# Slot feed-forward: second product in two column halves, its outputs kept in SBUF and turned by one 32x32 block transpose, combine in two row tiles of 64

## The diff under test

The second product of a slot is done in two halves of 96 columns, and the two halves go to different quarters of the output partitions: a quarter (32 partitions) holds 32 batch rows of one slot's column half, and four such pieces (of r and j) lie beside each other in one PSUM bank. VectorE adds the bias and keeps all groups in `y2` in SBUF, which four DMAs fill with the biases (repeated for the 32 batch rows) at the start of the stage. After the last group one VectorE instruction turns every 32x32 block, so that the slots of a column half stand on 64 partitions, in ring buffer 2. `combine` does two products of 64 rows and 96 columns for each sequence, in two row tiles and two PSUM banks. The table `ytab` and the transfers to and from it are gone. The order of the slots is changed to match (in the host's layout and in the order in which dispatch reads `dT`).

```diff
--- before.py
+++ after.py
@@ -36,6 +36,14 @@
 HG = 128 // HPAD
 NG = NH // HG
 TB = T // HPAD
+
+
+def slot_rows():
+
+    rows = np.arange(NS)
+    par, rest = rows // SH, rows % SH
+    gr, r, j = rest // 4, rest // 2 % 2, rest % 2
+    return SH * r + SC * gr + 2 * j + par
 
 
 def head_at(r, s):
@@ -692,7 +700,8 @@
         g.yT = sb("yT", [128, KQ, SH, B])
         g.combT = sb("combT", [128, B, T])
         dispatch(nc, A, g)
-        g.y2 = sb("y2", [128, B, D])
+        g.y2 = sb("y2", [128, SH, HALF])
+        g.y2T = g.ring[2][:, 0:B * HALF].rearrange("p (b d) -> p b d", b=B)
         slot_ffn(nc, A, g)
         combine(nc, A, g)
 
@@ -941,7 +950,8 @@
                     for k in range(KQ):
                         for r in range(2):
                             mm = pe.matmul(b_y[64 * r:64 * r + 64, b, k, :], u[:, q * CH + b, 64 * k:64 * k + 64],
-                                           dT[:, i, b, SH * r:SH * (r + 1)], start=True, stop=True,
+                                           dT[:, i, b, :].rearrange("p (q g two j) -> p two g j q", q=2, two=2, j=2)[:, r],
+                                           start=True, stop=True,
                                            tile_position=(0, 64 * r))
                 mm.then_inc(s_yp, 1)
 
@@ -965,34 +975,20 @@
         hid = sb("hid", [128, 2, F])
         hT = sb("hT", [128, 2, NCK, 128])
         b1 = sb("b1", [128, NGR, NCK, SC])
-        y2g = sb("y2g", [128, 2, 2, D])
-        b2 = sb("b2", [2 * NS, D])
-        s_b2w = sem("b2w")
+        s_y2T = sem("y2T")
         s_b1, s_b2, s_h1, s_hid_a, s_hid_v, s_hTp, s_hb, s_gelu, s_y2p, s_y2s = (
             sem(n) for n in ("b1", "b2", "h1", "hid_a", "hid_v", "hTp", "hb", "gelu", "y2p", "y2s"))
-        s_y2 = sem("y2")
-        s_put = [sem(f"put_{i}") for i in range(2)]
         b_h = [[g.ps[:, 2 * n + r, 0:N2] for r in range(2)] for n in range(2)]
         b_hT = [g.ps[:, 4 + q, :] for q in range(3)]
-        b_y = [g.ps[:, 7, r * D:(r + 1) * D] for r in range(2)]
+        b_y = g.ps[:, 7, 0:2 * D].rearrange("p (m d) -> p m d", m=4)
         block = ctx.enter_context(nc.Block())
 
         @block.sync
         def _(sp):
             sp.dma_start(b1[:, :, :, :], A["slot_b1"].rearrange("p (g k c) -> p g k c", g=NGR, k=NCK)).then_inc(s_b1, 16)
-            sp.dma_start(b2[NS:2 * NS, :], A["fc2_b"]).then_inc(s_b2, 16)
-            by_group = A["ytab"].rearrange("(r s) b d -> s b r d", r=2)
-
-            def put(gr):
-                sp.wait_ge(s_y2s, gr + 1)
-                sp.dma_start(by_group[SC * gr:SC * gr + SC].rearrange("c b r d -> (c b) r d"),
-                             y2g[:, gr % 2, :, :]).then_inc(s_put[gr % 2], 16)
-
-            def fetch(gr):
-                sp.wait_ge(s_put[gr % 2], 16 * (gr // 2 + 1))
-                for r in range(2):
-                    s0 = SH * r + SC * gr
-                    sp.dma_start(g.y2[s0:s0 + SC, :, :], A["ytab"][s0:s0 + SC, :, :]).then_inc(s_y2, 16)
+            for quad in range(4):
+                sp.dma_start(g.y2[32 * quad:32 * quad + 32, :, :], A["fc2_b"][quad].unsqueeze(0).broadcast_to(
+                    [B, SH, HALF])).then_inc(s_b2, 16)
 
             for u in range(NU, NGR * PER):
                 gr, part = ORDER[u - NU]
@@ -1001,22 +997,6 @@
                 else:
                     sp.wait_ge(s_y2p, 2 * gr + part - 1)
                 load_unit(sp, A, g, u)
-                if part == PER - 1:
-                    put(gr)
-                    if gr >= 1:
-                        fetch(gr - 1)
-            put(NGR - 2)
-            fetch(NGR - 3)
-            fetch(NGR - 2)
-            put(NGR - 1)
-            fetch(NGR - 1)
-            sp.wait_ge(s_y2, 32 * NGR)
-
-        @block.gpsimd
-        def _(pool):
-            pool.wait_ge(s_b2, 16)
-            pool.tensor_copy(g.y2[NS:2 * NS, :, :], b2[NS:2 * NS, :].unsqueeze(1).broadcast_to([NS, B, D])).then_inc(s_b2w, 1)
-            pool.wait_ge(s_b2w, 1)
 
         @block.scalar
         def _(act):
@@ -1060,17 +1040,19 @@
 
             def y_copy(gr):
                 v.wait_ge(s_y2p, 2 * gr + 2)
-                if gr >= 2:
-                    v.wait_ge(s_put[gr % 2], 16 * (gr // 2))
-                v.tensor_copy(y2g[:, gr % 2, :, :], g.ps[:, 7, 0:2 * D].rearrange("p (r d) -> p r d", r=2)).then_inc(s_y2s, 1)
+                rows = g.y2[:, 4 * gr:4 * gr + 4, :]
+                v.tensor_tensor(rows, b_y, rows, ALU.add).then_inc(s_y2s, 1)
 
             v.wait_ge(s_b1, 16)
+            v.wait_ge(s_b2, 4 * 16)
             evacuate(0)
             for gr in range(NGR):
                 add_bias(gr)
                 if gr + 1 < NGR:
                     evacuate(gr + 1)
                 y_copy(gr)
+            v.wait_ge(s_y2s, NGR)
+            v.transpose(g.y2T.rearrange("p b d -> p d b"), g.y2[:, :, :].rearrange("p s d -> p d s")).then_inc(s_y2T, 1)
 
         @block.tensor
         def _(pe):
@@ -1111,10 +1093,14 @@
                     pe.wait_ge(s_gelu, 3 * gr + 2 + r)
                     if gr >= 1:
                         pe.wait_ge(s_y2s, gr)
-                    for k in range(FC):
-                        for c in range(SC):
-                            mm = pe.matmul(b_y[r][B * c:B * (c + 1), :], hT[:, gr % 2, FC * r + k, B * c:B * (c + 1)],
-                                           w2[:, c, k, :], start=(k == 0), stop=(k == FC - 1), tile_position=(0, B * c))
+                    for j in range(2):
+                        for k in range(FC):
+                            for quad in range(4):
+                                c, half = 2 * j + quad % 2, quad // 2
+                                mm = pe.matmul(b_y[32 * quad:32 * quad + 32, 2 * r + j, :],
+                                               hT[:, gr % 2, FC * r + k, B * c:B * (c + 1)],
+                                               w2[:, c, k, half * HALF:(half + 1) * HALF], start=(k == 0),
+                                               stop=(k == FC - 1), tile_position=(0, 32 * quad))
                     mm.then_inc(s_y2p, 1)
 
             first(0)
@@ -1127,7 +1113,7 @@
 
 def combine(nc, A, g):
 
-    NB = 8
+    NB = 4
     with ExitStack() as ctx:
         def sem(name):
             return g.phase_sem("c_" + name)
@@ -1140,14 +1126,19 @@
             for b in range(B):
                 if b >= NB:
                     pe.wait_ge(s_res, b - NB + 1)
-                pe.matmul(g.ps[0:T, b % NB, 0:D], g.combT[:, b, :], g.y2[:, b, :], start=True, stop=True).then_inc(s_mm, 1)
+                for half in range(2):
+                    rows = slice(NS * half, NS * half + NS)
+                    mm = pe.matmul(g.ps[0:T, 2 * (b % NB) + half, 0:HALF], g.combT[rows, b, :], g.y2T[rows, b, :],
+                                   start=True, stop=True, tile_position=(NS * half, 0))
+                mm.then_inc(s_mm, 1)
 
         @block.vector
         def _(v):
             for b in range(B + 1):
                 if b < B:
                     v.wait_ge(s_mm, b + 1)
-                    v.tensor_tensor(g.h[:, b, :], g.ps[0:T, b % NB, 0:D], g.h[:, b, :], ALU.add).then_inc(s_res, 1)
+                    two = g.h[:, b, :].rearrange("p (two d) -> p two d", two=2)
+                    v.tensor_tensor(two, g.ps[0:T, 2 * (b % NB):2 * (b % NB) + 2, 0:HALF], two, ALU.add).then_inc(s_res, 1)
                 if b >= 1:
                     v.wait_ge(s_res, b)
                     v.bn_stats(g.stats[:, b - 1, :], g.h[:, b - 1, :]).then_inc(s_st, 1)
@@ -1861,8 +1852,9 @@
         "a0_wv": np.concatenate([a["L0_attn_Wv"], a["L0_attn_bv"][None]], 0),
         "a0_bo": a["L0_attn_bo"],
     }
-    q.update({"norm_w": a["L0_ffn_norm_weight"], "slots": a["L0_ffn_slots"], "slot_scale": a["L0_ffn_scale"],
-              "fc2_b": a["L0_ffn_fc2_bias"]})
+    rows = slot_rows()
+    q.update({"norm_w": a["L0_ffn_norm_weight"], "slots": a["L0_ffn_slots"][rows], "slot_scale": a["L0_ffn_scale"][rows],
+              "fc2_b": a["L0_ffn_fc2_bias"][rows].reshape(2, SH, 2, HALF).transpose(2, 0, 1, 3).reshape(4, SH, HALF)})
     w1 = a["L0_ffn_fc1_weight"].reshape(2, NGR, 2, 2, KQ, 64, F)
     q["slot_w1"] = w1.transpose(1, 2, 0, 5, 3, 4, 6).reshape(2 * NGR, 128, UNIT)
     w2 = a["L0_ffn_fc2_weight"].reshape(2, NGR, SC, FC, 128, D)
@@ -1900,7 +1892,6 @@
          for k, v in arrays.items()}
 
     A["out"] = nc.dram_tensor("out_h", (NTOK + 128, D), F32, kind="ExternalOutput").ap()
-    A["ytab"] = nc.dram_tensor("ytab", (NS, B, D), F32, kind="Internal").ap()
     A["xtab"] = nc.dram_tensor("xtab", (NTOK + 128, DX), F32, kind="Internal").ap()
     return A
```

## The computation

```python
def _L0_ffn_ref(x, slots, scale, fc1_weight, fc1_bias, fc2_weight, fc2_bias, norm_weight):
    ...
    dispatch_w = jax.nn.softmax(logits, axis=-1)
    combine_w = jax.nn.softmax(logits, axis=-2)
    y = jnp.einsum('btd,bst->bsd', xn, dispatch_w)
    y = jnp.einsum('sio,bsi->bso', fc1_weight, y) + fc1_bias
    y = jax.nn.gelu(y, approximate=False)
    y = jnp.einsum('sio,bsi->bso', fc2_weight, y) + fc2_bias
    out = jnp.einsum('bsd,bst->btd', y, combine_w)
    return out
...
h = h + _L0_ffn_ref(_layernorm(h, axis=-1), ...)
h = h + _L1_attn_ref(_layernorm(h, axis=-1), L1_attn_Wq, L1_attn_Wk, L1_attn_Wv)
h = h + _L1_ffn_ref(_layernorm(h, axis=-1), L1_ffn_Wr, L1_ffn_W1, L1_ffn_b1, L1_ffn_W2, L1_ffn_b2)
```

## Where the time went without the edit

| | before |
|---|---|
| median of 3 runs | 1052.59 us (1038.08 to 1054.64) |
| the profiled execution, its own time | 1037.26 us |
| the profiled execution, span | 1035.4 us |
| mean granted TensorE clock in it | 0.859 of full speed |
| PE, share of the span busy | 77% |
| DVE, share of the span busy | 55% |
| ACT, share of the span busy | 41% |
| read from and written to HBM | 105.82 and 12.71 MB |

### One profiled run, no edit

How to read it: one execution, slowest core, us unless ns; L and a number is a source line. 1 busy time by engine, 2 the same in 40 slices (tenths; PEclk the granted TensorE clock), 3 DMA queues, 4 the chain that set the end, 5 groups by cost and what they waited for, 6 DMA issues and landing times. The chain is left out here.

```text
span 1035.4 us, 22524 instructions
## 1 busy us (share of the span) xinstructions
PE 796.6 (77%) x7540; PEld 656.9 (63%) x7541; DVE 570.2 (55%) x1423; ACT 425.8 (41%) x1022; POOL 323.4 (31%) x326
## 2 busy tenths in 40 slices
PE   3499999998799754445524988892459999999994
PEld 2378888886687432222322766671449999999993
DVE  1637777777862211111115788876956555556552
ACT  4346767675632211111000577653614444444441
POOL 1311111210042000000000377751774555555552
PEclk8759999999955988777857999995569999999997
DMA  9391000000000999999513800003412323223221
GB/s 279 96 429 77 2 0 0 0 0 1 2 2 12 402 425 355 358 370 347 216 26 109 352 1 1 0 1 103 122 56 41 53 51 54 48 49 50 50 51 20
DMA packets 36207, 119.38 MB, mean 115 GB/s; under 512 B 7666, under 2 KB 26580, under 8 KB 31732
## 3 DMA queue, kind: packets, MB, share of 16 engines
q1 hardware_dynamic: 25300, 105.92, 28.2%
q0 software_dynamic: 10848, 12.67, 7.3%
HBM read 105.82 MB, written 12.71 MB: 114 GB/s over the span
## 5 line engine op out<-in xcount | busy, mean ns | idle before, releaser
L1708 POOL DMA_INDIRECT out_h<-x_ys,idx x55 | 87.2, 1586 | 99.8 <-ACT x_ys L1733 78.1
L1832 PE MATMUL psum<-w_pairs,x_h_hi 128*128 x330 | 101.8, 370 | 1.8 <-DVE x_h_lo L1760 1.1
L1834 PE MATMUL psum<-w_pairs,x_h_lo 128*128 x330 | 82.8, 251 | 0.0
L1760 DVE TENSOR_TENSOR x_h_lo<-psum,x_h_hi 128x384 fp32r<-128x384 f32 x110 | 56.2, 552 | 38.4 <-ACT x_h_hi L1729 38.4
L1092 PE MATMUL psum<-flat,m_yT 64*32 64x384 f32 x672 | 45.5, 631 | 40.0 <-issue 38.7
L1284 POOL MEMSET b_ones<- 96x96 f32 x1 | 0.2, 179 | 220.9 <-POOLq L131 220.9
L1733 ACT ACTIVATE x_ys<-x_ys,cw 128x192 f32<-128x192 f32 x55 | 25.1, 456 | 103.8 <-DVE x_ys L1771 103.8
L1116 PE MATMUL psum<-flat,f_hT 128*32 128x192 f32 x624 | 38.5, 411 | 37.7 <-DMA flat<-in_slot_w 37.7
L1832 PEld LDWEIGHTS psum<-w_pairs,x_h_hi 128*128 128x128 f32 x330 | 61.9, 188 | 4.0 <-issue 4.0
L1729 ACT ACTIVATE x_h_hi<-psum 128x384 fp32r<-128x384 f32 x110 | 48.0, 489 | 36.9 <-PE psum L1821 36.9
L1834 PEld LDWEIGHTS psum<-w_pairs,x_h_lo 128*128 128x128 f32 x330 | 62.9, 191 | 0.1
(11 more groups left out here) (280 smaller groups left out, 2337.5 us busy)
## 6 DMA issues: line engine op xcount, KB each, us to landing
flat<-in_slot_w SPq DMA_DIRECT2D x27, 2304.0 KB, 31.2
ring_last<-in_slot_w SPq DMA_DIRECT2D x5, 2304.0 KB, 33.6
flat<-in_moe_w SPq DMA_DIRECT2D x1, 10752.0 KB, 29.1
flat<-in_x_patches SPq DMA_DIRECT2D x4, 1536.0 KB, 15.6
out_h<-flat SPq DMA_DIRECT2D x1, 2304.0 KB, 12.2
xtab<-flat SPq DMA_DIRECT2D x4, 576.0 KB, 4.0
ytab<-f_y2g SPq DMA_DIRECT2D x8, 192.0 KB, 34.3
m_y<-ytab SPq DMA_DIRECT2D x16, 96.0 KB
```

Of the source, the lines that this page charges most:

```text
L1708: pool.indirect_dma_start(out=A["out"][:, :], out_offset=bass.IndirectOffsetOnAxis(ap=g.idx[:, i:i + 1], axis=0), in_=ys[:, i % 2, :], in_ ...
L1760: v.tensor_tensor(h_lo[:, 3 * n:3 * n + 3, :], b_hT[n], h_hi[:, 3 * n:3 * n + 3, :].bitcast(F32), ALU.subtract).then_inc(s_hl, 1)
L1832: pe.matmul(b_y[u % 2], h_hi[:, k, :], g.w_pairs[:, :, k, bass.ds(e, 1), :].rearrange("p two a d -> p two (a d)"), start=(k == 0), stop=False)
L1834: mm = pe.matmul(b_y[u % 2][:, 1, :], h_lo[:, k, :], g.w_pairs[:, 1, k, bass.ds(e, 1), :].rearrange("p a d -> p (a d)"), start=False, stop ...
```

## Forecast, written ahead of the run

It took the slot stage as bound by weight transfers and the tail by the DRAM trip; -16 - 18 + 2 + 1 = -31 us, from 1052.6 to about 1021 us, with 1002 to 1038 us in 8 of 10 cases.

## Measured

New time over old: 0.9633, so faster.

| | before | after |
|---|---|---|
| median | 1052.63 us (10 runs, 1037.38 to 1054.64) | 1013.1 us (10 runs, 998.79 to 1015.58) |
| ratio to before, 95% interval | | 0.9633 (0.9549 to 0.9717) |
| profiled execution, span | 1035.4 us | 1000.5 us |
| PE / DVE / ACT busy | 77 / 55 / 41% | 80 / 58 / 43% |
| read from and written to HBM | 105.82 and 12.71 MB | 105.77 and 11.14 MB |

A forecast was written before the change was run, and what follows sets the result against it.

The forecast's parts named there:

- 16 us saved: Between last PSUM copy and combine: removing the DRAM trip's 22.1 us wait, leaving 6 us for transpose and block change.
- "a bit over half" of 32 us, 18 us: Slot stage transfers: no output bytes and 428 GB/s save at most 32 us; 18 counted, as buffers free when products end.
- The queue also held back weights for 60.4 us: Slot stage: the queue held weights back 60.4 us waiting for puts; cited in support of the 18 us transfer gain.
- The doubled instructions of the second product, +2 us: After the last weights: twice the instructions of half the columns could take the second product from 2.16 to 4 us.
- the bias fill "1 to 2 us": Start of the slot stage: filling 1.6 MB of biases costs 1 to 2 us, entered in the sum as +1.
- The transpose, "3.5 to 4.5 us": Tail before the combine: block transpose of 3072 values per partition at 1.1 to 1.5 ns a value.
- 2 us for the change of block: Tail before the combine: allowance for the change of block, part of the 6 us left of 22.
- The combine: as said: Combine after the slot stage: stays bound by VectorE's two operations per sequence; no term in the sum.

## Review

### Why the prediction was right, and where its reasons were not

**The main cause of the gain.** Call stage the time from the slot feed-forward's first product to its last move out of PSUM, and tail the wait from the end of that move to the combine's first product. The change took the stage from 183.8 to 160.5 us and the tail from 22.1 to 5.8 us. The kernel before brought each group's outputs back from DRAM by fetches that write four partitions of 24 KB each, in the same queue as the weights. While such a fetch runs, the transfers fall from about 425 to about 100 GB/s for some 5 us, and the stage is bound by its transfers. The change takes the fetches away. With these fetches alone left out of the kernel before, for seven of the eight groups, the stage took 160.8 us and the tail 11.5 us. Laid over 128 partitions instead, with the same bytes and waits, they gave 163.2 and 11.3 us and a ratio of 0.9623, the same as the change's 0.9633. So 20.6 + 10.8 = 31.4 us of the 39.6 us won in the stage and the tail are the shape of these transfers. (Three profiles of the changed kernel's stage, two of them of variants of it, agree within 1 us: 160.5, 161.1 and 161.5 us.) Why a narrow fetch slows the transfers beside it is not shown. It is not the length of its packets: cut into pieces of 768 bytes, to the same four partitions, the fetches left the kernel at 1.0028 of before. Whether few partitions or few DMA engines matter was not separated.

**The time and direction: right.** 1021 us was forecast and 1013.1 us measured; in medians 31 us were expected and 39.5 us came. The prediction let the transfers regain their undisturbed rate, which was right, but it did not say what disturbed them, and the waits that it named did not.

**The tail, "16 us saved": the size was right (16.3 us), the reason only for a third.** The step read the 22.1 us as nothing but the last group's trip through DRAM. With that trip alone put back into the changed kernel, the tail was 11.3 us, only 5.5 us more than without it. The other 10.8 us went with the narrow fetches of earlier groups, of which groups 5 and 6 were issued just before the last put. The timeline before had a hint: the last put was issued 3.7 us after its data was ready, and 9.0 us passed until the fetch behind it, where an undisturbed put lands in 2.0 us.

**The transfers, "a bit over half" of 32 us, 18 us: under-sized.** The prediction worked out that without the outputs' bytes, at the undisturbed rate, the stage could be 32 us shorter at most, and took 18 us since buffers come free only as products end. It was 23.3 us. That undisturbed transfers would run at 428 GB/s was right (425 to 429 GB/s in 20 us windows of the middle of the stage). Waiting for free buffers cost little: the DMA engines are 98% busy from 342.3 to 494.6 us. Most of the gain, 20.6 us, is not the bytes, since it came with all of them still moved.

**"The queue also held back weights for 60.4 us": this step was wrong.** The prediction meant that the queue which issues the weights stands still while it waits for puts. Without the waits for the puts of seven groups, but with the fetches, the stage took 184.7 us, no less than before. With 32.6 us of such waits kept and the fetches laid over 128 partitions it took 163.2 us. In the kernel before the weights landed over 30 us (median) after their issue, and no wait for a put lasted longer than 9.2 us; so much was already issued, it seems, that the queue could afford to wait.

**The doubled instructions of the second product, +2 us, with the bias fill "1 to 2 us": the first did not come.** The last second product took 2.19 us against 2.16 us, at full clock in both: half the columns, twice the instructions, the same time. Its instructions overlap in the trace: before, one took 0.33 us on average and 48 took 2.16 us; after, one took 0.25 us and 96 took 2.19 us. The fill held VectorE up for 7.2 us (its first copy ran at 347.60 us, ScalarE's at 340.36 us), more than thought; but with the wait for the fill moved behind the first copies the stage was 161.1 us against 160.5 us, so that delay cost nothing. The fill's bytes are part of what the transfers carry; their share alone was not measured.

**The transpose, "3.5 to 4.5 us" and 2 us for the change of block: two errors that cancelled by luck.** It took 5.44 us for 3072 values per partition, 1.77 ns a value where a copy or addition takes 0.56 us for 384, 1.46 ns a value; the hand-over took 0.3 us. Together 5.8 us, where 6 us had been set aside. (The bias addition took 0.56 us in the place of a copy of 0.56 us, so it added nothing to the tail.)

**The combine: as said,** bound by VectorE's two operations per sequence, 19.5 us against 20.6 us with the end of its norm statistics.

The Trainium skill, page "SBUF — State Buffer", section "Door 1: The DMA port swizzle", says that a transfer's rate hangs on how many of 16 ports its partitions reach, that partitions 0 to 3 reach one (27.6 GB/s measured there), and that a partition and the one 32 above it share a port. By that page both fetches of a group, to partitions 4g to 4g+3 and 32+4g to 32+4g+3, go through one port, and its rate would give an estimated 7.1 us for their 196,608 bytes. The trace is near it: with nothing else in the queue they took 8.2 us from issue to landing, 24 GB/s, of which their eight packets filled 6.1 us, 32 GB/s, a little above that page's rate. No run shows which port a packet used. That the wide transfers beside such a narrow one slow down too is shown by the four-fold dips of this case.

### What to carry to other kernels

Look at the GB/s of the slices beside the busy share of the DMA engines: a stretch that is busy at a quarter of the usual rate was here the mark of a transfer of bad shape, and a small one can cost more than its bytes (1.4 MB of fetches cost 31 us beside 61 MB of weights). Before a trip through DRAM is taken out, try to give it another shape; most of its price may lie there. And before a wait of the issuing queue is counted as a cost, see how long issued work takes to land: here waits of up to 9.2 us, against over 30 us from issue to landing, cost nothing that could be seen.

### What the runs showed of the hardware

- Two fetches of 96 KB, each to four partitions, take 8.2 us alone, and while they run beside the weights all transfers together move about 100 GB/s instead of 425; weights' packets of 18 KB that mostly took 0.7 us took up to 2.9 us. Pieces of 768 bytes to four partitions took 0.075 us on average (those of the puts, from 128 partitions, counted in), to 128 partitions 0.038 us.
- One 32x32 block transpose of 128 x 3072 float32 with strided input and output took 5.44 us.
- A second product of 48 instructions of 192 columns took 2.16 us, and the same product of 96 instructions of 96 columns 2.19 us, both at full clock on four column tiles.
